# Four graph layers on one core: the last group's state split into a kept and a new part, and more clock-keeping products in the head

## The chip, the cores and the metric

The kernel runs on one core of a Trainium2 chip. The metric is the device time of one execution in microseconds (us); lower is better. Before the change the median of three runs is 494.13 us (492.98 to 494.68).

## The reference

64 graphs of 128 nodes with 128 features each, with an integer adjacency matrix `adj` per graph. Four residual layers follow each other, each fed with `relu(layernorm(x))`:

```
h = relu(layernorm(x));  x = x + L0(h, adj)    # attention over neighbours, elu, projection
h = relu(layernorm(x));  x = x + L1(h, adj)    # attention with relation scores
h = relu(layernorm(x));  x = x + L2(h, adj)    # attention
h = relu(layernorm(x));  x = x + L3(h, adj)    # three GRU steps over neighbour sums
# one GRU step of L3: aggr = A^T (h W_i), then with gi from aggr and gh from h
r = sigmoid(i_r + h_r);  z = sigmoid(i_z + h_z);  n = tanh(i_n + r * h_n)
h = (1 - z) * n + z * h
```

## The kernel before

The graphs are worked through in 16 groups of four, so a tile is 128 x 512. Each group passes layers L0, L1, L2 and the three GRU steps k = 1, 2, 3. Several groups are in flight at once, each in another layer; groups 1 and 3 run L0 in tiles of their own (`S0`, borrowed from the GRU of step 3).

Nothing is scheduled at run time. Each engine has one list, written out by hand as calls such as `neighbour_sum(1, 13, ...)` (step, group), and works strictly through it; semaphores tie the lists together. TensorE's list starts at line 2764 and ends at 3391, ScalarE's runs from 932 to 1592, VectorE's from 1909 to 2529, GpSimd's (POOL) from 496 to 751; SyncE issues the loads and one store per group (line 384), which waits for `y_done`.

TensorE. `product` (2690) is one 128 x 512 result from three float32r matmuls (high and low halves of the operands). A GRU step consists of `neighbour_sum` (aggregate, 2678), `hidden_candidate`, `hidden_reset`, `reset_products`, `candidate_products`, `update_products` and `new_state_transposed` (2728), which brings the state, kept as features x nodes, back to nodes x features. `update_products` is six matmuls, three from the hidden state and three from the aggregate. `keep_clock_up(n, bank)` (2547) multiplies the identity by itself n times into a bank that nobody reads; each call of it is two matmul records in the trace. Its argument `before` is a semaphore to wait for.

ScalarE. `sum_hi` and VectorE's `sum_lo` split the aggregate into its high and low part (`ag_hi`, `ag_lo`). `reset_gate` and `update_gate` compute tanh of half the argument, so a gate is (tanh + 1) / 2; `candidate` (896) computes n. `copy_values(g)` (814, form at line 807) copies the L2 projection out of the accumulators, which `score_pieces_2` on POOL and `scores_2` on TensorE wait for. `relation_transposed` writes hT and arhT (778, 779) for the scores of L1.

VectorE. After `reset_times_hidden` and `add_input_part` (1744), and after the candidate, the state is formed from POOL's `gru_diff` (428: diff = h - n):

```
update_times_diff:  gate_z = (tanh_z + 1) * diff          # 1754
new_state:          hTf[k+1] = 0.5 * gate_z + gate_r      # 1765
add_gru:            x_sb = x_sb + transposed state        # 1771, frees y_done
```

For step 3 of the last group the lists end with: TensorE `reset_products(3, 15)`, `new_state_transposed(3, 14)`, `candidate_products(3, 15)`, `update_products(3, 15)`, twelve clock-keeping products, `new_state_transposed(3, 15)`; ScalarE `candidate`, `update_gate`; POOL `gru_diff(3, 15)`; VectorE `update_times_diff(3, 15)`, `new_state(3, 15)`, `add_gru(15)`.

Of the kernel before, what the change touches and what calls it, by code (L numbers as in the profile page):

```python
# [49 lines left out]
def graph_layers_kernel(nc, x, adj, l0_w, l0_a, han_w, han_b, a_rel, t_rel, time_w, l2_w, l2_a,  # L50
# [18 lines left out]
    with ctx:  # L69
# [320 lines left out]
        def _(pool):  # L390
# [114 lines left out]
            rsqrt("L0", 2)  # L505
            rsqrt("L1", 0)
            score_pieces_0(2)
            attention_mask("L0", 3)
            residual_and_bias(1)
            rsqrt("L0", 3)  # L510
            attention_mask("L1", 1)
            rsqrt("L1", 1)
# [3 lines left out]
            residual_and_bias(2)  # L516
            score_pieces_2(0)
            residual_and_bias(3)
# [3 lines left out]
            rsqrt("L0", 4)  # L522
# [5 lines left out]
            rsqrt("L1", 3)  # L528
            attention_mask("L0", 4)
# [3 lines left out]
            gru_diff(1, 0)  # L533
            rsqrt("L0", 5)
            attention_mask("L2", 2)
# [9 lines left out]
            rsqrt("L0", 6)  # L545
            residual_and_bias(5)
            new_lo(2, 0)
            gru_diff(1, 1)
            rsqrt("L2", 3)
            attention_mask("L0", 6)  # L550
            new_lo(1, 1)
            residual_and_bias(6)
            rsqrt("L1", 5)
            rsqrt("L3", 2)
# [4 lines left out]
            score_pieces_2(3)  # L559
            new_lo(2, 1)  # L560
            attention_mask("L2", 3)
# [189 lines left out]
            gru_diff(3, 15)  # L751
# [3 lines left out]
        def _(act):  # L755
# [179 lines left out]
            copy_pieces("L0", 0)  # L935
            relu_part("L0", 0)
            relu_transposed("L0", 1)
# [11 lines left out]
            relation_transposed(0)  # L949
            copy_pieces("L0", 2)  # L950
            elu_negative(1)
# [9 lines left out]
            copy_values_0(3)  # L961
            layer_1_input(1)
            elu_exp(2)
# [26 lines left out]
            open_state_hi(0)  # L990
            sum_hi(1, 0)
            copy_prob("L1", 2)
            relu_transposed("L2", 1)
            copy_values(1)
            edges_in_place(1)
            copy_pieces("L0", 4)
            add_hidden_bias(1, 0)
            relu_part("L0", 4)
# [15 lines left out]
            exponentials("L1", 3)  # L1014
            relu_transposed("L0", 5)
            copy_prob("L1", 3)
            sum_hi(2, 0)
            add_hidden_bias(2, 0)
            edges_in_place(2)
# [13 lines left out]
            exponentials("L0", 5)  # L1033
            reset_gate(1, 1)
            add_hidden_bias(1, 1)
# [9 lines left out]
            elu_exp(5)  # L1045
            relu_part("L1", 4)
            exponentials("L2", 2)
            new_hi(1, 1)
            copy_prob("L2", 2)
            add_hidden_bias(3, 0)  # L1050
            reset_gate(3, 0)
            new_nodes(1, 1)
            exponentials("L1", 4)
            relu_transposed("L0", 6)
            sum_hi(2, 1)
            copy_prob("L1", 4)
            candidate(3, 0)
            update_gate(3, 0)
            open_nodes(2)
            add_hidden_bias(2, 1)  # L1060
# [3 lines left out]
            open_state_hi(2)  # L1064
            layer_1_input(5)
            relu_transposed("L2", 3)
            sum_hi(1, 2)
            candidate(2, 1)
            copy_pieces("L0", 6)
# [5 lines left out]
            reset_gate(1, 2)  # L1075
            new_nodes(2, 1)
            exponentials("L0", 6)
            copy_pieces("L2", 3)
# [27 lines left out]
            layer_1_input(6)  # L1106
            sum_hi(1, 3)
            copy_pieces("L0", 7)
# [38 lines left out]
            open_state_hi(4)  # L1147
            sum_hi(1, 4)
            layer_1_input(7)
# [38 lines left out]
            layer_1_input(8)  # L1188
            sum_hi(1, 5)
            copy_pieces("L0", 9)  # L1190
# [38 lines left out]
            layer_1_input(9)  # L1229
            sum_hi(1, 6)  # L1230
            copy_pieces("L0", 10)
# [38 lines left out]
            layer_1_input(10)  # L1270
            sum_hi(1, 7)
            copy_pieces("L0", 11)
# [38 lines left out]
            layer_1_input(11)  # L1311
            sum_hi(1, 8)
            copy_pieces("L0", 12)
# [38 lines left out]
            layer_1_input(12)  # L1352
            sum_hi(1, 9)
            copy_pieces("L0", 13)
# [38 lines left out]
            layer_1_input(13)  # L1393
            sum_hi(1, 10)
            copy_pieces("L0", 14)
# [38 lines left out]
            layer_1_input(14)  # L1434
            sum_hi(1, 11)
            copy_pieces("L0", 15)
# [37 lines left out]
            candidate(2, 11)  # L1474
            sum_hi(1, 12)
            update_gate(2, 11)
# [29 lines left out]
            candidate(3, 11)  # L1506
            sum_hi(1, 13)
            relu_transposed("L2", 14)
            candidate(2, 12)
            update_gate(2, 12)  # L1510
            copy_values(14)
            add_hidden_bias(1, 13)
            edges_in_place(14)
            reset_gate(1, 13)
            new_hi(2, 12)
            new_nodes(2, 12)
            copy_pieces("L2", 14)
# [78 lines left out]
        def _(dve):  # L1596
# [1823 lines left out]
```

## Time and profile before

| | |
|---|---|
| median of the runs | 494.13 us (492.98 to 494.68) |
| the profiled execution | 493.44 us, its span 491.3 us |
| mean granted TensorE clock | 0.992 |
| TensorE busy | 468.1 us, 95% of the span |
| VectorE, ScalarE, POOL busy | 431.6, 428.2, 361.4 us |
| first tenth of the span, TensorE | 60 to 80% busy in each slice of 12.3 us |
| loads | over by about 43 us; then only the stores |

The span goes from the first to the last instruction of the profiled execution; its time counts what lies around that as well. Granted clock 1.00 is 2.4 GHz and 0.50 is 1.2 GHz; a value between them in a stretch is a mix of the two. "PE" is TensorE, "DVE" VectorE, "ACT" ScalarE.

### The profile page before, as it was taken

Reading aid. Unit: us, or ns where it says so; the run is one execution under the profiler, and the core shown is the slowest. Engines: PE = TensorE matmul, PEld = TensorE weight load, DVE = VectorE, ACT = ScalarE, POOL = GpSimd, SP = SyncE. Lnnn points to the kernel's source line nnn. Section 1 sums busy time; section 2 is a strip of 40 time slices with the busy share of each in tenths; the row PEclk is TensorE's granted clock in tenths of the full one; section 3 lists DMA queues with packets and bytes.
Section 4 is the critical chain, followed back from the end, with each engine's and each line's share of the span. In section 5 each row is a group of like instructions: output and inputs, shape, how many; then the busy total and the mean of one; then the engine's idle time right before and its main releaser. Section 6 shows DMA issues by size and latency. Waiting matters only on the chain.

```text
span 491.3 us, 10113 instructions
## 1 busy us (share of the span) xinstructions
PE 468.1 (95%) x3038; PEld 398.8 (81%) x3038; DVE 431.6 (88%) x1335; ACT 428.2 (87%) x1021; POOL 361.4 (74%) x446
## 2 busy tenths in 40 slices
PE   6777888999999999999999999999999999999986
PEld 6656667888888989898888989898888888778775
DVE  8887899988999999999999999999989987978543
ACT  3688889998999999999999999999999898887642
POOL 6865698897977979787888879798875956663431
PEclk9997999999999999999999999999999999999999
DMA  7894000000000000000000000000000000000001
GB/s 169 205 290 112 1 2 2 1 1 1 24 2 2 21 2 23 0 25 0 23 1 3 23 0 24 1 23 1 24 1 24 2 23 0 24 0 23 18 4 44
DMA packets 20635, 14.37 MB, mean 29 GB/s; under 512 B 2656, under 2 KB 17760, under 8 KB 20576
## 3 DMA queue, kind: packets, MB, share of 16 engines
q1 hardware_dynamic: 19728, 13.41, 10.0%
q8 instruction: 30, 0.49, 0.4%
q10 hardware_dynamic: 848, 0.23, 0.3%
q14 instruction: 29, 0.24, 0.2%
HBM read 9.44 MB, written 4.19 MB: 28 GB/s over the span
## 4 chain that ended last, share of the span: by engine, by line
PE 73%; ACT 9%; DVE 6%; POOL 5%; issue 3%; DMA 2%; POOLq 0%; DVEq 0%; ACTq 0%
PE ps_side L2685 7%; PE ps_row L2544 5%; PE ps_row L2574 5%; PE ps_z L2691 4%; PE ps_side L2544 4%; PE ps_side L2691 4%; PE ps_z L2693 4%; PE ps_side L2693 4%; PE ps_side L2692 4%; PE ps_z L2692 4%; PE ps_L L2653 3%; PE ps_row L2660 3%; PE ps_L L2610 2%; PE ps_row L2670 2%; ACT prob_L L797 2%
## 5 line engine op out<-in xcount | busy, mean ns | idle before, releaser
L431 POOL TENSOR_TENSOR diff<-hTf,gate_r 128x512 f32<-128x512 f32 x48 | 63.7, 1335 | 24.1 <-ACT gate_r L898 24.0
L415 POOL TENSOR_TENSOR rstd_L<-veps_L,minus_half 128x4 f32<-128x4 f32 x62 | 69.6, 1123 | 5.2
L797 ACT ACTIVATE prob_L<-prob_L,negm_L 128x128 f32<-128x128 f32 x184 | 71.4, 398 | 0.0
L436 POOL TENSOR_TENSOR hT_lo<-hTf,hT_hi 128x512 fp32r<-128x512 f32 x32 | 41.6, 1301 | 34.5 <-ACT hT_hi L904 34.4
L1638 DVE SCALAR_TENSOR_TENSOR xn_L<-x_sb,stats_L,rstd_L 128x128 f32<-128x128 f32 x192 | 58.2, 368 | 6.1 <-ACT hN L856 3.7
L2685 PE MATMUL ps_side<-adj_sb,hN 128*128 128x128 f32 x384 | 51.5, 277 | 0.3 <-ACT hN L910 0.3
L2685 PEld LDWEIGHTS ps_side<-adj_sb,hN 128*128 128x128 f32 x384 | 47.9, 191 | 3.5 <-ACT hN L910 1.2
L460 POOL TENSOR_SCALAR mask_L<-adj_sb 128x512 bf16<-128x512 int32 x30 | 45.7, 1525 | 3.0 <-ACT adj_sb L919 1.5
L1626 DVE BATCH_NORM_STATS2 stats_L<-x_sb 128x6 f32<-128x256 f32 x124 | 45.8, 418 | 0.6 <-POOL rstd_L L415 0.4
L1740 DVE SCALAR_TENSOR_TENSOR gate_r<-gate_r,hidden_n 128x512 f32<-128x512 f32 x48 | 33.8, 705 | 8.2 <-ACT gate_r L887 5.9
L1754 DVE SCALAR_TENSOR_TENSOR gate_z<-gate_z,diff 128x512 f32<-128x512 f32 x48 | 34.1, 711 | 7.4 <-POOL diff L431 6.9
L1733 DVE TENSOR_TENSOR ag_lo<-ps_side,ag_hi 128x512 fp32r<-128x512 f32 x48 | 32.6, 680 | 7.9 <-ACT ag_hi L871 7.6
L898 ACT ACTIVATE gate_r<-gate_r,b_ih_cols 128x512 f32<-128x512 f32 x48 | 34.9, 727 | 4.1 <-DVE gate_r L1747 3.9
L887 ACT ACTIVATE gate_r<-ps_side,bias_r 128x512 f32<-128x512 f32 x48 | 32.7, 682 | 6.5 <-PE ps_side L2693 5.5
L797 ACT ACTIVATION_READ_ACCUMULATOR prob_L<-prob_L,negm_L 128x1 f32 x184 | 36.3, 197 | 0.0
L1747 DVE TENSOR_TENSOR gate_r<-gate_r,ps_row 128x512 f32<-128x512 f32 x48 | 32.8, 684 | 3.8 <-PE ps_row L2693 2.7
L871 ACT ACTIVATE ag_hi<-ps_side 128x512 fp32r<-128x512 f32 x48 | 28.8, 601 | 7.5 <-PE ps_side L2685 7.5
L893 ACT ACTIVATE gate_z<-ps_z,bias_z 128x512 f32<-128x512 f32 x48 | 33.1, 689 | 2.1 <-PE ps_z L2693 1.4
L1765 DVE SCALAR_TENSOR_TENSOR hTf<-gate_z,gate_r 128x512 f32<-128x512 f32 x48 | 33.4, 697 | 1.0
L879 ACT ACTIVATE hidden_n<-ps_hn,bias_n 128x512 f32<-128x512 f32 x48 | 32.8, 684 | 1.5 <-PE ps_hn L2693 1.2
L2574 PE MATMUL ps_row<-w_aug_L,hT_L 128*128 128x130 f32 x240 | 33.5, 284 | 0.4 <-ACT hT_L L772 0.4
L2574 PEld LDWEIGHTS ps_row<-w_aug_L,hT_L 128*128 128x128 f32 x240 | 30.5, 195 | 3.7 <-ACT hT_L L772 3.0
(238 smaller groups left out, 1543.1 us busy)
## 6 DMA issues: line engine op xcount, KB each, us to landing
out_dram<-x_sb SPq DMA_DIRECT2D x16, 256.0 KB, 2.3
x_sb<-in_x_dram SPq DMA_DIRECT2D x1, 768.0 KB, 8.4
adj_sb<-in_adj_dram SPq DMA_DIRECT2D x1, 768.0 KB, 7.1
x_sb<-in_x_dram SPq DMA_DIRECT2D x2, 256.0 KB, 4.8
adj_sb<-in_adj_dram SPq DMA_DIRECT2D x2, 256.0 KB, 5.2
w_ih_sb<-in_L_gnn_w_ih_dram SPq DMA_DIRECT2D x1, 192.0 KB, 4.8
w_hh_sb<-in_L_gnn_w_hh_dram SPq DMA_DIRECT2D x1, 192.0 KB, 5.0
w_l_sb<-in_L_gnn_weight_dram SPq DMA_DIRECT2D x1, 192.0 KB, 3.3
```

The costliest lines, as they stand in the source:

```text
L415: nc.gpsimd.tensor_tensor(rstd[u][:, :], veps[u][:, :], minus_half[:, :], ALU.pow).then_inc(rstd_done[s], 1)
L431: nc.gpsimd.tensor_tensor(diff[k][:, :], hTf[k][:, :], gate_r[k][:, :], ALU.subtract).then_inc(diff_done[k], 1)
L436: nc.gpsimd.tensor_tensor(hT_lo[k + 1][:, :], hTf[k + 1][:, :], hT_hi[k + 1][:, :].bitcast(F32), ALU.subtract).then_inc(new_hT_lo[k], 1)
L460: nc.gpsimd.tensor_scalar(mask[u][:, :], adj_g, 0, None, ALU.is_le if s == "L0" else ALU.is_equal)\
L797: nc.scalar.activation(part(prob[u], b), part(prob[u], b), ACT.Exp, bias=negm[u][:, b:b + 1], scale=-1.0, accum_out=psum_row[u][:, b:b + 1])\
L1626: last = nc.vector.bn_stats(stats[u][:, b:b + 2, :].rearrange("p b c -> p (b c)"), pair.rearrange("p (b d) -> p d b", b=2))
L1638: nc.vector.scalar_tensor_tensor(part(xn[s], b), graph(x_sb, g, b), stats[s][:, b, 1:2], rstd[s][:, b:b + 1].to_broadcast([P, D]), ALU.sub ...
L2544: last = nc.tensor.transpose(part(dst, b), part(src, b), ident[:, :])
L2574: last = nc.tensor.matmul(projected_half(u)[:, b // 2, (b % 2) * DA:(b % 2 + 1) * DA], part(hT[u], b), w_aug[s][:, :], start=True, stop=True)
L2685: last = nc.tensor.matmul(part(ps_mix, b), part(hN[k], b), graph(adj_sb, g, b).bitcast(F32), start=True, stop=True)
L2691: nc.tensor.matmul(dst[:, :], w_lo, v_hi[:, :], start=start, stop=False)
L2692: nc.tensor.matmul(dst[:, :], w_hi, v_lo[:, :], start=False, stop=False)
```

## The change

The last step of the last group is written as h' = 0.5 (t + 1) h - 0.5 (t - 1) n, with t the tanh of the update gate. The first part (`kept_state`) needs no candidate: it is formed on VectorE, transposed into the bank of L1 and added to x by itself; the second part (`negated_candidate`) is transposed and added afterwards. POOL's `gru_diff(3, 15)` is gone; the update gate's products are split and moved, the gate stands ahead of the candidate on ScalarE, and `sum_lo(3, 15)` stands ahead of `new_state(3, 14)` on VectorE. In the head of TensorE's list there are 18 more clock-keeping products between `scores_0(2)` and `han_projection(3)`, written to `ps_hn`, and two calls are merged and moved. All lists were reordered in many places, mostly by swaps of neighbours. The diff, cut:

```diff
@@ POOL's list, head and end @@
+            rsqrt("L0", 0)
             attention_mask("L0", 0)
-            rsqrt("L0", 0)
             score_pieces_0(0)
+            residual_and_bias(0)
+            attention_mask("L0", 1)
             rsqrt("L0", 1)
-            attention_mask("L1", 0)
-            attention_mask("L0", 1)
             score_pieces_0(1)
-            residual_and_bias(0)
...
+            rsqrt("L1", 3)
             rsqrt("L2", 1)
+            score_pieces_0(4)
             attention_mask("L1", 3)
-            score_pieces_0(4)
             open_lo(0)
...
             new_lo(2, 15)
-            gru_diff(3, 15)
@@ ScalarE's list @@
+            relu_transposed("L0", 1)
             relu_part("L0", 0)
-            relu_transposed("L0", 1)
...
+            copy_pieces("L0", 9)
             sum_hi(1, 5)
-            copy_pieces("L0", 9)
...
             reset_gate(3, 15)
+            update_gate(3, 15)
             candidate(3, 15)
-            update_gate(3, 15)
@@ VectorE: new functions, list @@
+            def kept_state(g):
+                dve.wait_ge(z_done[3], g + 1)
+                nc.vector.scalar_tensor_tensor(diff[3][:, :], gate_z[3][:, :], 1.0, hTf[3][:, :],
+                                               ALU.add, ALU.mult).then_inc(diff_done[3], 1)
+            def negated_candidate(g):
+                dve.wait_ge(n_done[3], g + 1)
+                dve.wait_ge(z_done[3], g + 1)
+                dve.wait_ge(new_hN_in_psum[3], g)
+                nc.vector.scalar_tensor_tensor(hTf[4][:, :], gate_z[3][:, :], 1.0, gate_r[3][:, :],
+                                               ALU.subtract, ALU.mult).then_inc(new_h[3], 1)
+            def add_kept_state(g):
+                dve.wait_ge(new_hN_in_psum[3], g + 1)
+                nc.vector.scalar_tensor_tensor(group(x_sb, g), ps["L1"][:, :], 0.5,
+                                               group(x_sb, g), ALU.mult, ALU.add)\
+                    .then_inc(zdiff_done[3], 1)
+            def add_candidate(g):
+                dve.wait_ge(zdiff_done[3], g + 1)
+                dve.wait_ge(new_hN_in_psum[3], g + 2)
+                nc.vector.scalar_tensor_tensor(group(x_sb, g), ps_mix[:, :], -0.5,
+                                               group(x_sb, g), ALU.mult, ALU.add)\
+                    .then_inc(y_done, 1)
...
+            centre(11)
             update_times_diff(3, 4)
-            centre(11)
...
             update_times_diff(3, 14)
+            sum_lo(3, 15)
             new_state(3, 14)
-            sum_lo(3, 15)
             reset_times_hidden(3, 15)
             add_input_part(3, 15)
+            kept_state(15)
             add_gru(14)
-            update_times_diff(3, 15)
-            new_state(3, 15)
-            add_gru(15)
+            negated_candidate(15)
+            add_kept_state(15)
+            add_candidate(15)
@@ TensorE: new functions, list @@
+            def hidden_update(k, g, before):
+                bank_free(before)
+                product(ps_z, *hidden(k, 1), True, False)
+            def incoming_update(k, g):
+                pe.wait_ge(ag_lo_done[k], g + 1)
+                product(ps_z, *incoming(k, 1), False, True).then_inc(z_in_psum[k], 1)
+            def kept_state_transposed(g):
+                pe.wait_ge(diff_done[3], g + 1)
+                transpose_graphs(ps["L1"], diff[3], new_hN_in_psum[3])
...
             scores_0(0)
-            keep_clock_up(4, ps["L1"])
             project("L0", 1, None)
-            keep_clock_up(6, ps["L1"])
+            keep_clock_up(12, ps["L1"])
             mix_0(0)
...
+            count_above(*FLAG_SUMS[0])
             open_layer("L0", 2)
-            count_above(*FLAG_SUMS[0])
-            keep_clock_up(5, ps["L1"])
+            keep_clock_up(4, ps["L1"])
...
             scores_0(2)
+            keep_clock_up(1, ps_hn, (s_prep_dve, PREP_TRANSPOSED - 1))
             han_projection(1)
             prob_transposed("L1", 0)
+            keep_clock_up(4, ps_hn)
             open_layer("L0", 3)
             mix("L1", 0, xn["L1"])
             mix_0(2)
             project("L0", 3, (values_copied["L0"], 2))
+            keep_clock_up(8, ps_hn)
             pieces_transposed("L0", 3)
             open_layer("L1", 1)
+            keep_clock_up(2, ps_hn)
             scores_0(3)
             open_layer("L2", 0)
             scores_1(1)
             project("L2", 0, (values_copied["L0"], 2))
             han_projection(2)
+            keep_clock_up(2, ps_hn)
             mix_0(3)
...
             prob_transposed("L2", 0)
+            keep_clock_up(1, ps_hn)
             han_projection(3)
...
             pieces_transposed("L0", 13)
+            candidate_products(2, 8, (values_copied["L0"], 13))
             neighbour_sum(1, 9, (ag_lo_done[2], 8))
-            candidate_products(2, 8, (values_copied["L0"], 13))
             update_products(2, 8, (z_done[3], 7))
...
             hidden_reset(3, 15, (r_done[2], 15))
+            hidden_update(3, 15, (z_done[2], 15))
             reset_products(3, 15)
+            candidate_products(3, 15, (pre_n_done[2], 15))
+            incoming_update(3, 15)
             new_state_transposed(3, 14, (ag_lo_done[3], 15))
-            candidate_products(3, 15, (pre_n_done[2], 15))
-            update_products(3, 15, (z_done[2], 15))
-            keep_clock_up(12, ps["L0"])
+            keep_clock_up(3, ps["L0"])
+            kept_state_transposed(15)
+            keep_clock_up(1, ps["L0"])
             new_state_transposed(3, 15, (y_done, 14))
```

The swap of `neighbour_sum(1, g)` and `candidate_products(2, g - 1)` stands in the diff for g = 3 to 11 and 13; for g = 14 it goes the other way.

## Rows read from the trace of the kernel before

**Rows 1.** The page: busy us, share of the span and instructions of each engine.

```profile
PE 468.1 (95%) x3038; PEld 398.8 (81%) x3038; DVE 431.6 (88%) x1335; ACT 428.2 (87%) x1021; POOL 361.4 (74%) x446
```

**Rows 2.** Stretches: length, busy us (instructions) of PE, PEld, DVE, ACT, POOL, clock, DMA, GB/s.

```profile
42.00:50.00 8.00, 6.80 (x35) 5.98 (x36) 5.28 (x21) 6.04 (x16) 4.18 (x5) 0.57 0.02 4
50.00:80.00 30.00, 26.27 (x171) 19.79 (x169) 27.28 (x106) 26.86 (x71) 24.53 (x34) 1.00 0.00 1
80.00:460.00 380.00, 378.41 (x2460) 325.49 (x2459) 349.61 (x1061) 354.16 (x848) 295.35 (x349) 1.00 0.04 11
```

**Rows 3.** Timeline of PE, 42 to 50 us: start, us, engine, line, operation [idle before].

```profile
42.35 0.23 PE L2583 MATMUL ps_side<-unit_b,pieces_S 128*128 128x128 bf16 x1 [2.24 <-POOL pieces_S L477]
...
44.12 0.61 PE L2588 MATMUL ps_side<-spread_S,piecesT_S 128*128 128x512 bf16 x1 [0.84 <-ACT piecesT_S L820]
...
46.23 1.92 PE L2610 MATMUL ps_L<-arhT,hT_L 128*128 128x128 f32 x8
47.94 1.86 PE L2574 MATMUL ps_row<-w_aug_L,hT_L 128*128 128x130 f32 x8
```

**Rows 4.** Timeline of PE, 15 to 31 us: the same operations at full clock, clock-keeping products.

```profile
15.36 1.50 PE L2551 MATMUL ps_L<-ident 128*128 128x128 f32 x12
...
20.86 0.38 PE L2588 MATMUL ps_side<-spread_S,piecesT_S 128*128 128x512 bf16 x1 [1.27 <-issue]
...
26.58 1.16 PE L2574 MATMUL ps_row<-w_aug_L,hT_L 128*128 128x130 f32 x8 [0.20 <-ACT hT_L L772]
...
30.70 0.38 PE L2607 MATMUL ps_L<-mask_L,ident_b 128*128 128x512 bf16 x1
30.91 1.05 PE L2610 MATMUL ps_L<-arhT,hT_L 128*128 128x128 f32 x8
```

**Rows 5.** Timeline of ACT, 44 to 50 us.

```profile
44.58 0.68 ACT L779 ACTIVATE arhT<-ps_L,arel_slope 128x512 f32<-128x512 f32 x1
...
46.05 0.60 ACT L772 ACTIVATE hT_L<-ps_row 128x512 f32<-128x512 f32 x1 [0.26 <-PE ps_row L2544]
...
49.83 0.60 ACT L807 ACTIVATE projected_sb_L<-ps_row 128x520 f32<-128x520 f32 x1 [1.66 <-PE ps_row L2574]
```

**Rows 6.** Timeline of PE, 479 to 484 us: step 3 of the last group.

```profile
479.72 0.40 PE L2692 MATMUL ps_side<-hT_lo,whh_hi 128*128 128x512 f32 x1
479.95 0.40 PE L2693 MATMUL ps_side<-hT_hi,whh_hi 128*128 128x512 f32 x1
480.27 0.50 PE L2691 MATMUL ps_side<-ag_hi,wih_lo 128*128 128x512 f32 x1
...
483.38 0.40 PE L2693 MATMUL ps_z<-ag_hi,wih_hi 128*128 128x512 f32 x1
```

**Rows 7.** Timeline of all engines, 482 to 489 us: the last chain.

```profile
482.74 0.69 DVE L1747 TENSOR_TENSOR gate_r<-gate_r,ps_row 128x512 f32<-128x512 f32 x1
...
483.46 0.72 ACT L898 ACTIVATE gate_r<-gate_r,b_ih_cols 128x512 f32<-128x512 f32 x1 [1.48 <-DVE gate_r L1747]
...
484.26 1.27 POOL L431 TENSOR_TENSOR diff<-hTf,gate_r 128x512 f32<-128x512 f32 x1 [5.62 <-ACT gate_r L898]
485.63 0.69 DVE L1754 SCALAR_TENSOR_TENSOR gate_z<-gate_z,diff 128x512 f32<-128x512 f32 x1 [1.61 <-POOL diff L431]
486.36 0.69 DVE L1765 SCALAR_TENSOR_TENSOR hTf<-gate_z,gate_r 128x512 f32<-128x512 f32 x1
...
487.20 0.63 PE L2544 MATMUL ps_side<-ident,hTf 128*128 128x128 f32 x4 [0.74 <-DVE hTf L1765]
487.86 0.69 DVE L1771 TENSOR_TENSOR x_sb<-x_sb,ps_side 128x512 f32<-128x512 f32 x1 [0.81 <-PE ps_side L2544]
```

**Rows 8.** Timelines of ACT, DVE and PE, 281 to 287 us: aggregate of step 1.

```profile
281.50 0.61 ACT L871 ACTIVATE ag_hi<-ps_side 128x512 fp32r<-128x512 f32 x1
...
283.88 0.67 DVE L1733 TENSOR_TENSOR ag_lo<-ps_side,ag_hi 128x512 fp32r<-128x512 f32 x1
...
286.10 0.40 PE L2691 MATMUL ps_side<-ag_hi,wih_lo 128*128 128x512 f32 x1
```

More of the change, by code:

```diff
@@ L990, in _ @@
             open_state_hi(0)
+            copy_prob("L1", 2)
+            copy_pieces("L0", 4)
+            relu_transposed("L2", 1)
+            edges_in_place(1)
             sum_hi(1, 0)
-            copy_prob("L1", 2)
-            relu_transposed("L2", 1)
             copy_values(1)
-            edges_in_place(1)
-            copy_pieces("L0", 4)
+            relu_part("L0", 4)
             add_hidden_bias(1, 0)
-            relu_part("L0", 4)
             layer_1_input(3)
@@ L1045, in _ @@
             elu_exp(5)
+            exponentials("L2", 2)
+            reset_gate(3, 0)
             relu_part("L1", 4)
-            exponentials("L2", 2)
-            new_hi(1, 1)
             copy_prob("L2", 2)
             add_hidden_bias(3, 0)
-            reset_gate(3, 0)
+            new_hi(1, 1)
             new_nodes(1, 1)
             exponentials("L1", 4)
-            relu_transposed("L0", 6)
+            edges_in_place(2)
             sum_hi(2, 1)
             copy_prob("L1", 4)
+            update_gate(3, 0)
+            relu_transposed("L0", 6)
+            add_hidden_bias(2, 1)
             candidate(3, 0)
-            update_gate(3, 0)
             open_nodes(2)
-            add_hidden_bias(2, 1)
             copy_values_0(6)
@@ L1958, in _ @@
             more_relations(1)
+            norm_stats("L0", 4)
             inverse_sum("L0", 3)
@@ L2928, in _ @@
             pieces_transposed("L0", 7)
+            candidate_products(2, 2, (values_copied["L0"], 7))
             neighbour_sum(1, 3, (ag_lo_done[2], 2))
-            candidate_products(2, 2, (values_copied["L0"], 7))
             update_products(2, 2, (z_done[3], 1))
@@ L2966, in _ @@
             pieces_transposed("L0", 8)
+            candidate_products(2, 3, (values_copied["L0"], 8))
             neighbour_sum(1, 4, (ag_lo_done[2], 3))
-            candidate_products(2, 3, (values_copied["L0"], 8))
             update_products(2, 3, (z_done[3], 2))
@@ L3004, in _ @@
             pieces_transposed("L0", 9)
+            candidate_products(2, 4, (values_copied["L0"], 9))
             neighbour_sum(1, 5, (ag_lo_done[2], 4))
-            candidate_products(2, 4, (values_copied["L0"], 9))
             update_products(2, 4, (z_done[3], 3))
@@ L3042, in _ @@
             pieces_transposed("L0", 10)
+            candidate_products(2, 5, (values_copied["L0"], 10))
             neighbour_sum(1, 6, (ag_lo_done[2], 5))
-            candidate_products(2, 5, (values_copied["L0"], 10))
             update_products(2, 5, (z_done[3], 4))
@@ L3080, in _ @@
             pieces_transposed("L0", 11)
+            candidate_products(2, 6, (values_copied["L0"], 11))
             neighbour_sum(1, 7, (ag_lo_done[2], 6))
-            candidate_products(2, 6, (values_copied["L0"], 11))
             update_products(2, 6, (z_done[3], 5))
@@ L3118, in _ @@
             pieces_transposed("L0", 12)
+            candidate_products(2, 7, (values_copied["L0"], 12))
             neighbour_sum(1, 8, (ag_lo_done[2], 7))
-            candidate_products(2, 7, (values_copied["L0"], 12))
             update_products(2, 7, (z_done[3], 6))
@@ L3194, in _ @@
             pieces_transposed("L0", 14)
+            candidate_products(2, 9, (values_copied["L0"], 14))
             neighbour_sum(1, 10, (ag_lo_done[2], 9))
-            candidate_products(2, 9, (values_copied["L0"], 14))
             update_products(2, 9, (z_done[3], 8))
@@ L3232, in _ @@
             pieces_transposed("L0", 15)
+            candidate_products(2, 10, (values_copied["L0"], 15))
             neighbour_sum(1, 11, (ag_lo_done[2], 10))
-            candidate_products(2, 10, (values_copied["L0"], 15))
             update_products(2, 10, (z_done[3], 9))
@@ L3266, in _ @@
             open_gru(12)
+            candidate_products(2, 11, (pre_n_done[3], 10))
             mix("L1", 14, xn["L1"])
-            candidate_products(2, 11, (pre_n_done[3], 10))
             neighbour_sum(1, 12, (ag_lo_done[2], 11))
@@ L3299, in _ @@
             open_gru(13)
+            candidate_products(2, 12, (pre_n_done[3], 11))
             neighbour_sum(1, 13, (ag_lo_done[2], 12))
-            candidate_products(2, 12, (pre_n_done[3], 11))
             open_layer("L2", 14)
@@ L3327, in _ @@
             open_gru(14)
+            neighbour_sum(1, 14, (ag_lo_done[2], 13))
             candidate_products(2, 13, (pre_n_done[3], 12))
-            neighbour_sum(1, 14, (ag_lo_done[2], 13))
             open_layer("L2", 15)
```

186 lines of the change are left out of this document (92 added, 94 removed).

## The prediction

> **What bounds the kernel now.** I read the page first: TensorE is busy 95% of the span, the others 74 to 88% [rows 1]. That is a mean over stages, so next comes the table of stretches. From 80 to 460 us TensorE is busy 378.4 of 380 us at full clock [rows 2]: there the time is TensorE's own work, and nothing taken off another engine helps. In 50 to 80 us it is busy 26.3 of 30 us while VectorE and ScalarE stand at 27.3 and 26.9 [rows 2]: a filling stage in which the engines hand work to each other, and the loads are over (DMA share 0.00). In 42 to 50 us the granted clock is 0.57 [rows 2]; since it has only two levels, full and half, 8 x (1 - 0.57) x 2 = 6.9 us ran at 1.2 GHz. The TensorE timeline shows what came before: after the projection of group 3 it stood 2.24 us for POOL's pieces, did little, stood 0.84 us more, and then ran slow [rows 3]. A pause of 1.27 us at 20.86 had left the following work fast [rows 4].
>
> The end is a single chain: candidate on ScalarE, difference on POOL, two VectorE operations, transposes, the last addition [rows 7]. After that addition (488.55 us) the store takes the remaining 2.75 us of the span.
>
> **Part A, clock-keeping products in group 0's layer 2.** One call is two matmul records; 12 records took 1.50 us [rows 4], so a call is 0.25 us. The 18 added there are 4.5 us of TensorE (elsewhere in the head the count rises by one), against 2.24 + 0.84 us of gaps in rows 3 alone and others behind ScalarE's exponentials. The eight after the third group's projection last 2.0 us, inside the 2.24 us gap. The single one before han_projection(3) may delay that step by 0.25 us; I put it at 0, hidden by TensorE's wait for the L2 exponentials, and at +0.25 if that cover is gone.
>
> If the clock stays full, the slow steps shrink. The scores of layer 1 (line 2610) take 1.05 us instead of 1.92, the mask product ahead of them 0.38, the projection (line 2574) 1.16 instead of 1.86 [rows 3, 4]. They cannot start at once: the scores need arhT, which ScalarE ends at 44.58 + 0.68 = 45.26 [rows 5]. So mask product and scores run 45.3 to 46.6 (before: to 48.15), and the projection, whose hT is ready by about 46.3 (the copy at 46.05 moves up to where ScalarE is free, some 0.3 us earlier), runs 46.6 to 47.7 instead of 47.94 to 49.80. ScalarE waits for exactly this projection: 1.66 us idle before line 807 at 49.83 [rows 5]. Its exponentials of group 3 ended at 49.83 - 1.66 = 48.17 and move up with line 772, to about 47.85, so the copy starts there, **2.0 us** earlier; behind it stand POOL's pieces, the next relu_part and the layer-1 exponentials, all in order. I take -2.0. Ends: -3.4 (half of 6.9 us, all of it on the path) and 0 (the other engines keep the old pace).
>
> Does it reach the end? In 50 to 80 us nothing waits for a fixed moment, and from 80 us TensorE has no slack [rows 2], so an earlier start is an earlier end. What would be late next is VectorE, with 2.7 us of idle in those 30 us.
>
> **Part B, the reordered lists.** Most edits swap neighbours. In 10 places neighbour_sum(1, g) changes sides with candidate_products(2, g-1) and runs about 0.7 us later (three products at a pitch of 0.23 [rows 6]); in one it goes the other way. The same matmuls are issued. Its sum must become ag_lo before reset_products(1, g): ag_lo ended at 283.88 + 0.67 = 284.55 and the product was issued at 286.10 [rows 8], 1.55 us of slack against 0.7, and ScalarE took the sum late anyway (281.50). Cost 0; ends -0.5 and +0.8, that is 0.08 us per place either way. POOL's list moves masks behind score pieces, VectorE's swaps short operations, and the early ScalarE swaps cross only work already waiting: 0, ends -1 and +1 for the filling stage. No DMA moves but the stores of the last groups, which follow y_done.
>
> **Part C, the last step.** Three hidden-update products now precede reset_products(3, 15). TensorE had 0.3 us free there: the last hidden product was issued at 479.95, the next one at 480.27 [rows 6]. With a pitch of 0.23 the three go out at 480.18, 480.41, 480.64 and reset_products starts at 480.87, 0.60 late; it no longer restarts from a stop (first product 0.50 us), so its end is 0.5 late. That delays add_input_part to 483.24 and the candidate to 483.96, ending 484.68. The transposes of group 15's predecessor move behind the products and the update gate needs only three more products after the candidate's: the last ends at about 483.1 instead of 483.78 [rows 6], so the gate, now ahead of the candidate on ScalarE, is done by 483.8.
>
> VectorE then runs kept_state 483.95 to 484.65, add_gru(14) to 485.3, and negated_candidate, which waits for the candidate and for this queue, 485.3 to 486.0 (about 0.69 us each, from line 1754). Before, POOL's 1.27 us and two VectorE steps ended at 487.05 [rows 7]. The kept transposes (0.63 us) run from 484.8 beside this; the last transposes 486.15 to 486.8, add_kept_state 486.0 to 486.7, add_candidate 486.8 to 487.5 instead of 487.86 to 488.55: **-1.1**. Ends: -1.6 if add_gru(14) does not stand in the way, -0.3 if one more 0.69 us operation lands on the chain. The three keeping products there fall in a pause.
>
> **Sum:** -2.0 + 0 - 1.1 = -3.1 us. The profiled execution took 493.44 us, 0.69 under the median of 494.13; so it would take 490.3, and the median **491.0**.
>
> **Rivals.** (1) *The other engines take the gain back.* ScalarE and VectorE are 90% busy in 50 to 80 us [rows 2]; were the two microseconds turned into waits for them, part C and some 0.4 us of A would remain: 492.6. Against it: ScalarE was visibly waiting for TensorE at 49.83. (2) *The clock falls all the same*, there or nearby, because the products do not meet what the gate looks for; only C remains: 494.13 - 1.1 = 493.0. For it: the row shows a fall, not its rule. The Trainium skill, "TensorE: Matmul & The Clock Gate", Part 1, calls the switch run-variable: one kernel had 6, 11 or 14 slow matmuls. By that page the saving would come in some executions only and the sum lie between -1.1 and -3.1; this case has one profile, which cannot show it. (3) *Slower: the dense stretch gets a stall.* If the later neighbour_sum makes ag_lo miss reset_products(1, g), every such group stops TensorE. It decides from a delay above the 1.55 us [rows 8]; to be slower by 0.3% it must eat 3.1 + 1.5 us, 0.46 us in each of 10 groups: 495.6. Against it: the sum moves by 0.7 us only. (4) *The new order also closes other pauses of the filling stage.* 30 - 26.3 = 3.7 us of TensorE pauses in 50 to 80 us [rows 2]; two thirds of them would add 2.4: 488.6.
>
> **Chances.** Forecast 0.55, rival 1 0.16, rival 2 0.09, rival 3 0.07, rival 4 0.13. A measurement can tell about 0.3% from no change, 1.5 us: below 492.65 is faster. Faster: 0.55 + 0.13 + half of rival 1 = 0.76; same: the rest of rival 1 and rival 2, 0.17; slower 0.07. The range goes from rival 4's 488.6 to just past rival 2, 493.3; its lower end also takes A at -3.4 with C at -1.6, and its upper end A at nothing. Outside lie rival 3 and the outer half of rival 4.
>
> **What would show it.** Right: no stretch below full clock at 42 to 50 us, ScalarE's copy at line 807 about 2 us earlier, the same lead at 80 us and at 460 us, no POOL difference in the last step, and 4.3 us instead of 5.8 from the start of the last input addition to the end of the last addition of the output. Wrong: the half clock elsewhere before 80 us (rival 2), the lead gone by 80 us (rival 1), waits of TensorE between 80 and 460 us beyond 2 us (rival 3), or a last addition held by a VectorE queue.

## The result, and the profile after

The changed kernel takes **490.35 us** (median of 6 runs, 489.80 to 492.16) against 494.40 us before (6 runs, 492.98 to 496.57): a ratio of 0.9922, 95% interval [0.9898, 0.9946]. The same kernel in later rounds: 490.34 us, 0.9926 [0.9909, 0.9943]. The profiled execution has a span of 487.9 us and a time of 489.80 us, 3.64 us under the one of before.

The page's busy line, and below it the three stretches of [rows 2] (length, busy us of PE, PEld, DVE, ACT, POOL, clock, DMA share, GB/s), changed kernel:

```profile
PE 465.1 (95%) x3033; PEld 399.9 (82%) x3064; DVE 430.6 (88%) x1336; ACT 427.9 (88%) x1021; POOL 358.5 (73%) x445
```

```profile
42.00:50.00 8.00, 6.32 (x51) 5.54 (x51) 6.24 (x27) 7.86 (x20) 6.83 (x10) 1.00 0.01 3
50.00:80.00 30.00, 25.81 (x170) 19.66 (x171) 28.14 (x105) 26.65 (x74) 23.12 (x31) 1.00 0.01 2
80.00:460.00 380.00, 376.82 (x2442) 326.29 (x2466) 347.02 (x1057) 353.30 (x844) 295.32 (x349) 1.00 0.04 11
```

The clock of the first stretch went from 0.57 to 1.00, and its TensorE instructions from 35 to 51. The busy times behind it need care. From 80 to 460 us this trace holds 2442 matmuls for 2466 weight loads (PEld), the one of before 2460 for 2459: some matmuls are missing from it. What that does to the busy time shows in the kernel "three parts" of the experiments, which has two traces: 378.6 us with 2466 matmuls for 2466 loads, 377.1 us with 2440 for 2463. So 376.8 us here against 378.4 before does not show that TensorE has more pauses, nor 25.8 against 26.3 us in 50 to 80 us; nothing shows that it became fuller either. Where the gain lies is read below from the starts of instructions.

TensorE's timeline of the changed kernel, 40 to 47 us (start, us, line, operation, idle before), where [rows 3] stood:

```profile
40.24 1.95 PE L2580 MATMUL ps_hn<-ident 128*128 128x128 f32 x16
42.64 0.23 PE L2612 MATMUL ps_side<-unit_b,pieces_S 128*128 128x128 bf16 x1 [0.45 <-POOL pieces_S L477]
...
45.95 1.05 PE L2639 MATMUL ps_L<-arhT,hT_L 128*128 128x128 f32 x8
46.84 1.06 PE L2603 MATMUL ps_row<-w_aug_L,hT_L 128*128 128x130 f32 x8
```

The sixteen records are the eight calls behind the projection: 1.95 us where 2.24 us of idle stood. The scores take 1.05 us (1.92 before), the projection 1.06 (1.86). ScalarE's copy, ahead of which [rows 5] had 1.66 us of idle, now follows without a pause and 1.87 us earlier (47.96 instead of 49.83):

```profile
47.96 0.58 ACT L806 ACTIVATE projected_sb_L<-ps_row 128x520 f32<-128x520 f32 x1
```

The last chain, all engines, changed kernel, beside [rows 7]:

```profile
481.04 0.69 DVE L1746 TENSOR_TENSOR gate_r<-gate_r,ps_row 128x512 f32<-128x512 f32 x1
...
481.71 0.69 DVE L1776 SCALAR_TENSOR_TENSOR diff<-gate_z,hTf 128x512 f32<-128x512 f32 x1
481.76 0.72 ACT L897 ACTIVATE gate_r<-gate_r,b_ih_cols 128x512 f32<-128x512 f32 x1
482.32 0.68 DVE L1770 TENSOR_TENSOR x_sb<-x_sb,ps_side 128x512 f32<-128x512 f32 x1
...
482.92 0.68 DVE L1784 SCALAR_TENSOR_TENSOR hTf<-gate_z,gate_r 128x512 f32<-128x512 f32 x1
...
483.75 0.63 PE L2573 MATMUL ps_side<-ident,hTf 128*128 128x128 f32 x4 [0.41 <-DVE hTf L1784]
484.49 0.69 DVE L1798 SCALAR_TENSOR_TENSOR x_sb<-ps_side,x_sb 128x512 f32<-128x512 f32 x1 [0.28 <-PE ps_side L2573]
```

From the start of the last input addition (481.04) to the end of the last addition (485.18) it takes 4.14 us, against 5.81. The candidate is there at 482.48, but the negated candidate starts at 482.92, behind the addition of group 14's state: 0.44 us in VectorE's queue.

**Where the time went.** I followed one ScalarE operation, the copy of hN that each group has once, through both traces. How much earlier it starts than before is the *lead*:

| kernel (one trace each) | 64 us | 143 us | 305 us | 452 us | end of the last addition |
|---|---|---|---|---|---|
| changed | 1.75 | 1.15 | 1.80 | 2.08 | 3.37 |
| clock-keeping products alone | 1.95 | 1.96 | 2.01 | 1.95 | 1.97 |
| last step alone | -0.09 | -0.12 | -0.07 | -0.13 | 1.15 |
| nine swaps alone | -2.05 | -2.34 | -1.76 | -1.46 | -1.46 |
| the three parts | 1.52 | 1.49 | 2.13 | 2.45 | 3.73 |
| the three parts + filling orders | 2.20 | 1.35 | 1.87 | 1.92 | 3.21 |
| the three parts + later orders | 1.82 | 1.76 | 2.30 | 2.49 | 3.76 |
| changed, without the products | 0.32 | -0.51 | 0.10 | 0.31 | 1.59 |

So in the changed kernel 1.75 us come from the head, 0.60 are lost again by 143 us, 0.93 are won in the dense stage, and 3.37 - 2.08 = 1.29 in the last step: 3.37 us. Between the columns it was lower still: ScalarE's copy of a projection at 115.8 us has a lead of 0.69.

The products alone, the three parts, and the three parts with the later orders have the same lists up to 64 us, and their leads there are 1.95, 1.52 and 1.82 us. So some 0.4 us between two rows is the difference of single executions; what counts is how a lead changes along its row.

### The profile page after: what moved, and what is told of

It reads as the page before. It is cut to its first block, busy times and chain, and to the rows that moved or that the text cites. A ratio compares the mean times of both kernels' runs of the same rounds, so it can differ in the third digit from the quotient of the medians.

```text
span 487.9 us, 10132 instructions
## 1 busy us (share of the span) xinstructions
PE 465.1 (95%) x3033; PEld 399.9 (82%) x3064; DVE 430.6 (88%) x1336; ACT 427.9 (88%) x1021; POOL 358.5 (73%) x445
## 4 chain that ended last, share of the span: by engine, by line
PE 78%; DVE 9%; ACT 6%; issue 3%; POOL 1%; DMA 1%; DVEq 0%; ACTq 0%; POOLq 0%
PE ps_side L2714 8%; PE ps_row L2573 5%; PE ps_row L2603 4%; PE ps_side L2720 4%; PE ps_side L2573 4%; PE ps_z L2720 4%; PE ps_side L2721 4%; PE ps_side L2722 4%; PE ps_z L2721 4%; PE ps_z L2722 4%; PE ps_row L2689 3%; PE ps_L L2682 3%; PE ps_L L2639 3%; PE ps_row L2675 2%; PE ps_hn L2720 2%
## 5 line engine op out<-in xcount | busy, mean ns | idle before, releaser
L415 POOL TENSOR_TENSOR rstd_L<-veps_L,minus_half 128x4 f32<-128x4 f32 x62 | 65.6, 1058 | 5.2
L436 POOL TENSOR_TENSOR hT_lo<-hTf,hT_hi 128x512 fp32r<-128x512 f32 x32 | 42.0, 1313 | 35.7 <-ACT hT_hi L903 35.5
L460 POOL TENSOR_SCALAR mask_L<-adj_sb 128x512 bf16<-128x512 int32 x30 | 46.0, 1534 | 1.6 <-ACT adj_sb L918 1.6
L442 POOL TENSOR_TENSOR hT_lo<-hTf,hT_hi 128x512 fp32r<-128x512 f32 x16 | 22.2, 1390 | 15.5 <-ACT hT_hi L864 15.5
L1764 DVE SCALAR_TENSOR_TENSOR hTf<-gate_z,gate_r 128x512 f32<-128x512 f32 x47 | 32.3, 690 | 0.9
L457 POOL TENSOR_SCALAR mask_L<-adj_sb 128x512 bf16<-128x512 int32 x16 | 31.4, 1960 | 2.3 <-DVE wait_rider L1607 1.3
```

Of the source, the lines that this page charges most:

```text
L415: nc.gpsimd.tensor_tensor(rstd[u][:, :], veps[u][:, :], minus_half[:, :], ALU.pow).then_inc(rstd_done[s], 1)
L436: nc.gpsimd.tensor_tensor(hT_lo[k + 1][:, :], hTf[k + 1][:, :], hT_hi[k + 1][:, :].bitcast(F32), ALU.subtract).then_inc(new_hT_lo[k], 1)
L460: nc.gpsimd.tensor_scalar(mask[u][:, :], adj_g, 0, None, ALU.is_le if s == "L0" else ALU.is_equal)\
```

## The experiments

### The parts alone

Clock-keeping alone: the kernel before with only

```diff
+            keep_clock_up(1, ps_hn, (s_prep_dve, PREP_TRANSPOSED - 1))
+            keep_clock_up(4, ps_hn)
+            keep_clock_up(8, ps_hn)
...
```

> The kernel before with the 18 clock-keeping products alone, nothing reordered. Theory (the products hold the clock, and the start won is kept): granted clock 1.00 in every stretch, ScalarE's copy of the L2 projection about 1.9 us earlier (48.0 instead of 49.83), the lead still 1.5 to 2.0 us at 80, 196 and 460 us, time 1.5 to 2.0 us below the kernel before, growing by nothing per group. Rival (the filling stage eats the lead whatever the lists' order): clock 1.00 and the same earlier copy, but a lead of 1.3 us or less from 80 us on.

Measured: 491.90 us (491.48 to 492.19), ratio 0.9939 [0.9927, 0.9952] to 495.09 us before in these rounds. The lead is 1.95 us at 64 us and 1.95 at 452: it neither shrinks nor grows, so the rival by which the other engines eat it falls. The gain by medians, 3.2 us, is larger than in the one trace, because executions of before differ, as shown further down.

The last step alone: the kernel before with the new functions and the new ends of the lists,

```diff
+            hidden_update(3, 15, (z_done[2], 15))
             reset_products(3, 15)
...
+            kept_state_transposed(15)
```

> The kernel before with the new last step alone (kept state, split update products, gate ahead of candidate, later new_state(3, 14)). Theory: everything up to the neighbour sum of step 3 of the last group unchanged (lead 0 within 0.1 us), and from that sum's first product to the end of the last addition 9.5 us instead of 10.8, so 1.2 to 1.3 us less. Rival (the shorter end needs the other edits of the lists): under 0.7 us less.

Measured: 493.25 us (12 runs), ratio 0.9977 [0.9958, 0.9996]. Until 452 us its trace is 0.13 us behind before's; its last addition ends 1.15 us ahead: 1.28 us from the last step.

The nine swaps alone, with ScalarE's sum_hi one place later:

```diff
+            candidate_products(2, 8, (values_copied["L0"], 13))
             neighbour_sum(1, 9, (ag_lo_done[2], 8))
-            candidate_products(2, 8, (values_copied["L0"], 13))
```

> The kernel before with the nine swaps of neighbour_sum(1, g) and candidate_products(2, g-1), g = 3 to 11, and ScalarE's sum_hi(1, g) one place later to match; nothing else. Theory (the earlier candidate sum lets ScalarE deliver hT of layer 2 before TensorE asks for it): the L2 projection takes 0.81 us from its first to the next matmul instead of 0.91, the group period falls from 27.06 to about 26.95 us, and the lead grows by 0.10 to 0.13 us per group to 0.9 to 1.1 us at 460 us. Rival (the growing lead comes from the other swaps, POOL's and VectorE's): period 27.06, lead 0 at 460 us, or a loss of up to 0.1 us per group by the broken run of products.

Measured: 493.22 us (12 runs), ratio 0.9964 [0.9948, 0.9981]. I had put these swaps at nothing. Its profiled execution lost more clock than the one of before (0.97 in 50 to 80 us, where [rows 2] has 1.00) and is 2.05 us behind at 64 us and 2.34 at 143, but 1.46 at 452: 0.88 us won from 143 us on. The period between groups, over six of them from 196 to 359 us, falls from 27.05 to 26.94 us. Eight of the nine groups win 0.07 to 0.14 us each; the one of group 4 wins nothing (2.22 us behind at 169 us, 2.23 at 196).

What changes can be seen in one group. Kernel before, VectorE, ScalarE and TensorE:

```profile
308.70 0.69 DVE L1747 TENSOR_TENSOR gate_r<-gate_r,ps_row 128x512 f32<-128x512 f32 x1 [0.24 <-PE ps_row L2693]
...
309.19 0.27 ACT L820 ACTIVATE piecesT_L<-ps_row 32x128 bf16<-32x128 f32 x1
309.48 0.72 ACT L898 ACTIVATE gate_r<-gate_r,b_ih_cols 128x512 f32<-128x512 f32 x1
310.23 0.69 ACT L893 ACTIVATE gate_z<-ps_z,bias_z 128x512 f32<-128x512 f32 x1
310.82 0.59 ACT L772 ACTIVATE hT_L<-ps_row 128x512 f32<-128x512 f32 x1
...
311.46 1.16 PE L2574 MATMUL ps_row<-w_aug_L,hT_L 128*128 128x130 f32 x8
...
312.37 0.48 PE L2691 MATMUL ps_side<-hT_hi,whh_lo 128*128 128x512 f32 x1
```

The same in the changed kernel:

```profile
306.69 0.69 DVE L1746 TENSOR_TENSOR gate_r<-gate_r,ps_row 128x512 f32<-128x512 f32 x1
...
307.17 0.60 ACT L870 ACTIVATE ag_hi<-ps_side 128x512 fp32r<-128x512 f32 x1
307.66 0.72 ACT L897 ACTIVATE gate_r<-gate_r,b_ih_cols 128x512 f32<-128x512 f32 x1
308.27 0.68 ACT L892 ACTIVATE gate_z<-ps_z,bias_z 128x512 f32<-128x512 f32 x1
308.84 0.60 ACT L771 ACTIVATE hT_L<-ps_row 128x512 f32<-128x512 f32 x1
...
309.63 1.06 PE L2603 MATMUL ps_row<-w_aug_L,hT_L 128*128 128x130 f32 x8
...
310.44 0.48 PE L2720 MATMUL ps_side<-hT_hi,whh_lo 128*128 128x512 f32 x1
```

Before, the input addition waits 0.24 us for the candidate's products. On ScalarE the copy of the pieces (line 820) stands directly ahead of the candidate, the update gate starts 0.75 us behind the candidate's start, hT ends at 311.41, and TensorE's projection is issued at 311.46, 0.05 us later. From its start to the next product it needs 0.91 us. In the changed kernel the addition does not wait, and on ScalarE sum_hi (line 870) stands directly ahead of the candidate: the gate starts 0.61 us behind it, hT is there 0.19 us before the projection, and that needs 0.81 us. The trace has no idle time there; what shows is the longer operation (1.16 instead of 1.06 us).

Which of the two moves does it? In group 4 sum_hi changes places with `layer_1_input` instead, and already the kernel before has no copy of pieces directly ahead of the candidate:

```profile
173.52 0.69 DVE L1747 TENSOR_TENSOR gate_r<-gate_r,ps_row 128x512 f32<-128x512 f32 x1 [0.24 <-PE ps_row L2693]
...
174.29 0.73 ACT L898 ACTIVATE gate_r<-gate_r,b_ih_cols 128x512 f32<-128x512 f32 x1
174.91 0.70 ACT L893 ACTIVATE gate_z<-ps_z,bias_z 128x512 f32<-128x512 f32 x1
175.47 0.62 ACT L772 ACTIVATE hT_L<-ps_row 128x512 f32<-128x512 f32 x1
...
176.29 1.05 PE L2574 MATMUL ps_row<-w_aug_L,hT_L 128*128 128x130 f32 x8
177.09 0.47 PE L2691 MATMUL ps_side<-hT_hi,whh_lo 128*128 128x512 f32 x1
```

The addition waits the same 0.24 us, yet the gate starts 0.62 us behind the candidate, hT is there 0.20 us early, and the projection needs 0.80 us. So the wait ahead of the addition does not by itself make hT late, and taking it away won nothing in group 4. In the eight other groups of before the gate starts 0.74 or 0.75 us behind the candidate. This points to the move on ScalarE, the copy of the pieces away from its place directly ahead of the candidate. That move alone was not run, and why the gate starts later behind the copy is open.

### The three parts together

> The kernel before with these three parts together and none of the other reorderings. Theory (three parts add, and the other reorderings are worth nothing or cost in the filling stage): 1.9 + 0.9 + 1.3 = 4.1 us less, span about 487.2, 0 to 0.7 us faster than the changed kernel. Rival (the other reorderings are needed): 1 us or more slower than the changed kernel, span above 488.9.

Measured: 488.93 us (4 runs), ratio 0.9878 [0.9862, 0.9894]; no other new order is in it. That is below the 490.35 us of the changed kernel, which points to a cost of the other new orders. Two kernels split them at 115 us; the next runs were on another chip.

> The three parts that run alone (18 clock-keeping products, nine swaps, new last step) together with the changed kernel's other new orders of the filling stage (all lists up to 115 us), without its new orders after that. The three parts alone took 488.9 us, the changed kernel 490.4 us. Theory: the other new orders of the filling stage cost this difference, since VectorE writes values later beside POOL and TensorE's pauses between 66 and 115 us grow. Then about 490.2 us, and a lead over before that shrinks by about 1 us between 64 and 115 us, from 1.9 to 0.9 or less, and grows again by about 0.9 us over the dense stage. Rival: the new orders behind 115 us cost it. Then 488.9 us, and a lead that stays within 0.3 us between 64 and 115 us. Second rival: the difference lies in how executions differ. Then both this kernel and its counterpart lie between 489 and 490 us.

> The counterpart: the three parts together with the changed kernel's other new orders behind the filling stage only, the filling stage in the order of before. Theory (the filling orders cost the difference): about 488.9 us, like the three parts alone, with a lead within 0.3 us of theirs everywhere. Rival (the later orders cost it): about 490.2 us, with a lead that shrinks somewhere behind 150 us. Second rival: 489 to 490 us.

Measured: 490.66 us (490.46 to 490.93), ratio 0.9924 [0.9896, 0.9953], with the filling orders; 489.98 us (489.32 to 491.29), 0.9918 [0.9888, 0.9948], with the later ones. The lead of the first falls from 2.20 to 1.35 us between 64 and 143 us, that of the second stays (1.82, 1.76). All four traces with the filling orders lose there: 0.85 us here, 0.60 in the changed kernel, 0.85 in its trace of the last rounds, 0.83 without the products. So the traces put the loss into the filling stage. By the times alone the two do not differ: their intervals overlap.

TensorE's pauses, 75 to 100 us, in the changed kernel; the three parts with the filling orders have these three too (1.07, 0.56, 0.41):

```profile
76.26 1.16 PE L2675 MATMUL ps_row<-prob_L,values 128*128 128x128 f32 x8 [1.07 <-DVE values L1704]
...
79.33 0.63 PE L2573 MATMUL ps_side<-ident,hTf 128*128 128x128 f32 x4 [0.57 <-DVE hTf L1764]
...
99.16 0.39 PE L2662 MATMUL ps_row<-mask_L,ident_b 128*128 128x512 bf16 x1 [0.42 <-DVE spread_L L1812]
```

And with the three parts alone, whose next one after these is 0.15 us:

```profile
75.84 1.16 PE L2675 MATMUL ps_row<-prob_L,values 128*128 128x128 f32 x8 [0.70 <-DVE values L1704]
...
77.38 0.39 PE L2636 MATMUL ps_L<-mask_L,ident_b 128*128 128x512 bf16 x1 [0.38 <-ACT arhT L778]
...
78.81 0.63 PE L2573 MATMUL ps_side<-ident,hTf 128*128 128x128 f32 x4 [0.15 <-DVE hTf L1764]
```

One source of the later values shows on VectorE and POOL, changed kernel:

```profile
72.71 1.23 DVE L1739 SCALAR_TENSOR_TENSOR gate_r<-gate_r,hidden_n 128x512 f32<-128x512 f32 x1
```

```profile
72.09 1.30 POOL L424 TENSOR_TENSOR xb<-x_sb,hanb 128x512 f32<-128x512 f32 x1
```

With the three parts alone:

```profile
72.83 0.68 DVE L1739 SCALAR_TENSOR_TENSOR gate_r<-gate_r,hidden_n 128x512 f32<-128x512 f32 x1
```

```profile
73.14 1.52 POOL L424 TENSOR_TENSOR xb<-x_sb,hanb 128x512 f32<-128x512 f32 x1
```

The POOL list of the changed kernel brings POOL's xb there first, and VectorE's product of two SBUF tiles takes 1.23 us; where VectorE is first, it takes 0.68 and POOL 1.52. The Trainium skill, "SBUF — State Buffer", section "SBUF: two separate sides", has one lock for a VectorE operation with two SBUF inputs and a POOL operation that reads SBUF, held by whoever starts first. These rows agree: each time the one that starts second takes longer. That this collision is the whole loss was not tried.

### The clock

The changed kernel without its 18 products:

```diff
-            keep_clock_up(8, ps_hn)
...
```

> The changed kernel without its 18 clock-keeping products in the bank of hN; all else is kept. Theory: the clock falls again between 42 and 50 us in most executions and the runs spread over some 3 to 4 us, as those of before do: a median of 492.5 to 493.5 us, 2 to 3 us above the changed kernel, a profile with a granted clock of 0.6 to 0.8 in 40 to 50 us and a lead at 50 us of less than 0.5 us. Rival: the new orders of the filling stage close the pauses by themselves, so the products are not needed any more: 490 to 491 us, clock 1.00 and a lead of 1.9 us at 50 us.

Measured: 492.22 us (491.29 to 494.50, 12 runs), ratio 0.9964 [0.9942, 0.9986], 1.9 us above the changed kernel's median of the first rounds. The stretch of the fall:

```profile
40.00:50.00 10.00, 6.49 (x41) 5.78 (x41) 7.16 (x33) 8.39 (x21) 6.30 (x10) 0.83 0.03 8
```

The clock falls again, to a mean of 0.83 in 40 to 50 us, less deep than the 0.6 to 0.8 that I had put, and the loss is a little under the 2 to 3 us. The lead at 64 us is 0.32 us. The new orders do not replace the products.

What a lost clock is worth, by all 51 executions of before in the rounds of the experiments, sorted by their mean clock:

| mean clock | executions | span, us |
|---|---|---|
| 0.996 to 0.997 | 13 | 490.1 to 490.9 |
| 0.991 to 0.993 | 25 | 491.2 to 492.5 |
| 0.988 | 13 | 493.3 to 494.0 |

The mean also counts the end of the span, where no matmul runs any more: the trace of the shorter last stretch below has a mean of 0.997 with a clock of 1.00 up to 484.5 us and 0.50 in 485 to 487 us.

The profile of before (0.992, 491.3 us) is one of the middle group. With the products alone all six executions lie at 0.998 or 0.999 and 489.3 to 490.0 us. So they take away a loss that differs from execution to execution, between 0.1 and 4.7 us by the extremes of both.

### A shorter last stretch, and all on one chip

The state of group 14 is added where VectorE waits for the sums, out of a bank of its own:

```diff
-            keep_clock_up(2, ps["L0"])
+            state_transposed_to_l2(14)
...
             kept_state(15)
-            add_gru(14)
```

> The three parts together (488.9 us alone) with a shorter last stretch: the state of group 14 of the last step is made earlier, transposed into the bank of layer 2 in place of two clock-keeping products, and added while VectorE waits for the sums, so that this addition does not stand between the kept state and the negated candidate. Theory: the negated candidate waits 0.44 us less, so the last stretch, from the start of the last input addition to the end of the last addition, takes 3.7 instead of 4.1 us: 488.5 us, span about 0.4 us shorter. Rival: the earlier state of group 14 delays the state of group 15 of layer 2, on which the last sums hang; then the last input addition starts 0.3 to 0.7 us later and the time is 488.9 to 489.2 us.

Measured: 489.17 us (488.78 to 490.73), ratio 0.9898 [0.9868, 0.9928]. VectorE's timeline of it:

```profile
480.81 0.69 DVE L1746 TENSOR_TENSOR gate_r<-gate_r,ps_row 128x512 f32<-128x512 f32 x1
...
482.29 0.69 DVE L1789 SCALAR_TENSOR_TENSOR hTf<-gate_z,gate_r 128x512 f32<-128x512 f32 x1
...
483.86 0.69 DVE L1803 SCALAR_TENSOR_TENSOR x_sb<-ps_side,x_sb 128x512 f32<-128x512 f32 x1 [0.24 <-PE ps_side L2578]
```

The stretch takes 3.74 us instead of 4.13 with the three parts, as expected. But the lead fell by 0.32 us between 115 and 143 us, where both kernels have the same code, so nearly all of it was gone again. The traces show where: POOL's five short operations on the score pieces, and TensorE behind them. With the shorter last stretch:

```profile
114.69 0.41 POOL L485 TENSOR_TENSOR score_parts_L<-projected_sb_L,rstd_L 128x8 f32<-128x8 f32 x1 [2.99 <-ACT projected_sb_L L806]
...
116.92 0.21 POOL L477 TENSOR_TENSOR pieces_L<-parts_left_L,pieces_L 128x8 bf16<-128x8 f32 x1
...
117.19 0.23 PE L2617 MATMUL ps_row<-unit_b,pieces_L 128*128 128x128 bf16 x1 [0.30 <-POOL pieces_L L477]
```

With the three parts:

```profile
114.99 0.20 POOL L485 TENSOR_TENSOR score_parts_L<-projected_sb_L,rstd_L 128x8 f32<-128x8 f32 x1 [2.98 <-ACT projected_sb_L L806]
...
116.93 0.21 POOL L477 TENSOR_TENSOR pieces_L<-parts_left_L,pieces_L 128x8 bf16<-128x8 f32 x1
...
117.20 0.23 PE L2612 MATMUL ps_row<-unit_b,pieces_L 128*128 128x128 bf16 x1
```

The five take 2.44 us instead of 2.15, and TensorE waits 0.30 us for them. The nine swaps alone lost 0.3 us at the same place, with the same 0.41 us in POOL's first operation; the kernel before, the products alone and the three parts have 0.20. The lists are the same up to there, so this is not a cost of the shorter last stretch.

Because chips and clocks differ, four kernels were run in the same rounds:

> The three parts alone once more, now on the same chip and in the same rounds as the changed kernel, its later orders and the shorter last stretch, because the earlier comparison ran on two chips whose runs of before had medians of 495.1 and 493.8 us. Theory: spans of executions at a full mean clock 487.0 to 487.3 us, median 489.0 us, 1.0 to 1.4 us under the changed kernel of these rounds. Rival (the earlier gap was the chip): within 0.4 us of the changed kernel.

> The changed kernel itself in the same rounds. Theory: 490.2 us, span 487.9 us at a full clock. Rival (the earlier gap was the chip): 489.4 us or less.

> The three parts with the other new orders behind the filling stage, in the same rounds. Theory (the filling orders alone cost the gap; this kernel's trace had the lead of the three parts, 2.5 us at 479 us): within 0.3 us of the three parts at an equal clock. Rival (each half of the orders costs about half): 0.5 to 0.6 us above the three parts.

> The three parts with the shorter last stretch, in the same rounds. Its trace had 3.74 us from the start of the last input addition to the end of the last addition, against 4.13 us with the three parts. Theory: 0.3 to 0.4 us below the three parts at an equal clock, 488.6 us. Rival: the earlier state of group 14 gives it back ahead of the last input addition: within 0.15 us of the three parts.

| kernel | median, us | ratio to before (494.38 us) |
|---|---|---|
| three parts | 489.19 (488.63 to 491.31) | 0.9906 [0.9886, 0.9927] |
| changed | 490.34 (489.86 to 491.24) | 0.9926 [0.9909, 0.9943] |
| three parts + later orders | 489.49 (488.89 to 489.94) | 0.9905 [0.9889, 0.9922] |
| three parts + shorter last stretch | 489.30 (488.65 to 490.65) | 0.9901 [0.9883, 0.9918] |

The three parts are again 1.15 us below the changed kernel by medians, and 0.81 us earlier at 452 us in the traces (leads of 3.16 and 2.35). The intervals overlap, so the order rests on two sets of rounds and on the traces, not on one ratio. The later orders lie 0.3 us above the three parts by medians, too little for these intervals. The shorter last stretch has its 3.74 us again, and its trace again loses 0.3 us behind the same operation of POOL (0.41 us); by medians it is no faster than the three parts. Why that operation takes longer in some executions is open, and so is how often it does: for the shorter last stretch two traces of two have it.

## Why the prediction was right

It gave 491.0 us for the median and 490.3 for a profiled execution; 490.35 and 489.80 came, inside the range and faster, as the likeliest case had it. It put the saving at 3.1 us; the two profiled executions differ by 3.64, the medians by 4.05. Two of its three terms were right in their mechanism; the third was wrong in two places that nearly cancel.

- **Part A, -2.0:** right in size and place. The copy came 1.87 us earlier; alone the products give 1.95 us, all the way to the end. What the step left out is that one profile shows one execution of a spread: by medians A is worth 3.2 us alone and, in other rounds, 1.9 us in the changed kernel.
- **Part B, 0:** the step that failed, twice. "The same matmuls are issued. [...] Cost 0" looked only at whether the later neighbour_sum could still be in time, and the 1.55 us of slack did hold. It did not ask what stands ahead of the operation that TensorE waits for next: hT came 0.05 us before the projection, and with the two moves it comes 0.19 us before it, which saves 0.10 us in each of eight groups. The nine swaps won 0.88 us, outside my end of -0.5. The filling orders, also put at 0, lost 0.60 us in this trace and 0.83 to 0.85 in the three others that have them, within my end of +1. That the two errors nearly cancel is luck.
- **Part C, -1.1:** -1.29 in the changed kernel, -1.28 alone. The delay of the input addition was put at 0.5 and came to 2.08 - 1.70 = 0.38 us; 4.14 us from there to the end, 4.3 foretold. The queue behind the addition of group 14 is where the text had it.
- **The signs:** no half clock in 42 to 50 us, the copy 2 us earlier and no POOL difference came. "The same lead at 80 us and at 460 us" did not.
- **Rivals.** 1 (the others take the gain back) falls by the products alone. 2 (the clock falls all the same) is true of single executions: one of the six has a mean clock of 0.995 and 492.16 us, the others 0.999 to 1.000. Here the runs agree with the Trainium skill, "TensorE: Matmul & The Clock Gate", Part 1, which calls the switch at the start of a kernel run-variable: in this kernel it varies later too, and the last section shows it at one place. 3 did not come: between 80 and 460 us the trace lists no wait of TensorE for ag_lo, and the period fell. Its sign, waits beyond 2 us, cannot be counted to that accuracy from the busy time, because matmuls are missing from the trace. 4 did not come: in the filling stage the pauses shown above are longer than with the three parts.

## What to carry to other kernels

When two neighbours in a hand-written list change places, cost both: the one that comes later by its slack, and the one that comes earlier by following its reader, and the reader's readers, until a full engine is reached; on each engine of that path look at what stands directly ahead. Then look for a place that has the supposed cause without the loss: here group 4 had the same wait of 0.24 us and nothing to win. A wait of a tenth of a microsecond in each group does not appear as idle time; measure from one instruction's start to the next one's. Before busy times of two traces are compared, compare their counts of matmuls and weight loads. And where the clock falls in the profile, take several executions before giving it a price: here the price differed from execution to execution by up to 4 us.

## What the runs showed that was not expected

The same pause can keep the clock in one execution and lose it in another. In [rows 4] a pause of 1.27 us left the work behind it fast, and so it is with the three parts in the last rounds:

```profile
20.88 0.38 PE L2617 MATMUL ps_side<-spread_S,piecesT_S 128*128 128x512 bf16 x1 [1.27 <-issue]
...
22.09 1.16 PE L2699 MATMUL ps_row<-hanw,elu 128*128 128x128 f32 x8
```

With the shorter last stretch, the same list up to there:

```profile
21.46 0.59 PE L2622 MATMUL ps_side<-spread_S,piecesT_S 128*128 128x512 bf16 x1 [1.27 <-issue]
...
23.23 1.78 PE L2704 MATMUL ps_row<-hanw,elu 128*128 128x128 f32 x8
```

Its granted clock was 0.83 in 20 to 30 us, and at 64 us it is 1.78 us behind the three parts; 0.58 of that was there when the pause ended (21.46 against 20.88). The products in layer 2 of group 0 make the loss rarer; they do not end it. Whether products in this earlier pause would was not tried.
